# Layer statistics of attention from centred table rows: residual on TensorE, squares and sum on ScalarE

**Profiler page.** The page is one execution under the profiler, slowest core; times in us unless marked ns, Lnnn a source line. Parts: engine busy times, 40 slices in busy tenths (PEclk is TensorE's granted clock), DMA queues, the critical chain, the costliest instruction groups (busy, mean ns, idle before and its releaser), DMA issues. The chain is left out here.

```text
span 2811.7 us, 54044 instructions
## 1 busy us (share of the span) xinstructions
PE 2242.3 (80%) x19601; PEld 1932.5 (69%) x19601; DVE 2373.2 (84%) x5891; ACT 934.7 (33%) x1755; POOL 1840.0 (65%) x1861
## 2 busy tenths in 40 slices
PE   0776766149999999999999999999999999998000
PEld 0555655138888888888888888888888888887000
DVE  9999999978888888888888888788888888887476
ACT  3455555142232323223222322233222322332254
POOL 2533341067777777777777777777777777776674
PEclk9757666569999999999999999999999999999555
DMA  4111110122222222222222222222222222221343
GB/s 123 33 26 25 25 28 14 34 71 52 54 59 59 54 56 61 51 54 59 59 51 54 59 59 51 54 59 59 51 54 59 59 51 54 60 59 36 111 121 95
DMA packets 185643, 158.37 MB, mean 56 GB/s; under 512 B 87184, under 2 KB 164416, under 8 KB 184032
## 3 DMA queue, kind: packets, MB, share of 16 engines
q1 hardware_dynamic: 109600, 115.42, 13.6%
q0 software_dynamic: 58464, 35.81, 8.5%
q10 hardware_dynamic: 17392, 4.35, 0.7%
HBM read 99.57 MB, written 55.87 MB: 55 GB/s over the span
## 5 line engine op out<-in xcount | busy, mean ns | idle before, releaser
L687 POOL DMA_INDIRECT key_b<-node_table,src_i x1568 | 1540.7, 983 | 478.2 <-issue 478.2
L804 PE MATMUL ps_sort<-piece,work 128*128 128x256 bf16 x12288 | 1406.6, 273 | 21.6 <-DVE work L1255 21.6
L804 PEld LDWEIGHTS ps_sort<-piece,work 128*128 128x128 bf16 x12288 | 1190.0, 98 | 196.6 <-issue 64.2
L982 ACT ACTIVATE ex<-expo 128x136 f32<-128x136 f32 x128 | 40.5, 316 | 1234.5 <-DVE expo L1334 1234.5
L665 POOL DMA_INDIRECT shared<-vocabulary_rows,ids x128 | 155.2, 1213 | 268.8 <-DVE X L1165 195.9
L1354 DVE TENSOR_TENSOR shared<-iota,shared 128x1024 bf16<-128x1024 bf16 x512 | 319.5, 682 | 0.0
L804 PE MATMUL ps_att<-piece,work 128*128 128x256 bf16 x2304 | 268.6, 274 | 0.0
L1272 DVE TENSOR_TENSOR shared<-ps_sort,low_mask 128x512 f32<-128x512 f32 x256 | 165.0, 686 | 113.4 <-PE ps_att L804 85.2
L1255 DVE TENSOR_SCALAR work<-near_code 128x640 bf16<-128x640 bf16 (+1 forms) x1024 | 255.5, 321 | 0.0
L804 PEld LDWEIGHTS ps_att<-piece,work 128*128 128x128 bf16 x2304 | 224.9, 98 | 26.3
L1095 DVE TENSOR_TENSOR key_a<-key_b 128x1024 f32<-128x1024 f32 (+1 forms) x180 | 191.8, 1111 | 1.5
(11 more groups left out here) (258 smaller groups left out, 2564.5 us busy)
## 6 DMA issues: line engine op xcount, KB each, us to landing
spare<-row_codes SPq DMA_DIRECT2D x96, 320.0 KB
slot_rows<-orow SPq DMA_DIRECT2D x128, 204.0 KB, 1.9
key_b<-node_table,src_i POOLq DMA_INDIRECT x1568
expert_rows<-y_out SPq DMA_DIRECT2D x64, 256.0 KB
big<-expert_rows SPq DMA_DIRECT2D x8, 2048.0 KB, 7.9
spare<-row_codes SPq DMA_DIRECT2D x32, 256.0 KB
vocabulary_rows<-big SPq DMA_DIRECT2D x4, 1088.0 KB
result<-shared ACTq DMA_DIRECT2D x8, 512.0 KB, 9.5
```

What stands on the lines that cost most here:

```text
L687: pool.indirect_dma_start(grow[:, i % GROW, c, :], None, table, bass.IndirectOffsetOnAxis(ap=gidx[:, i * CH + c:i * CH + c + 1], axis=0)). ...
L804: m = pe.matmul(ps_own[s][:, c, :] if c < 4 else ps_fifth[s], onehot[:, s, l, c * P:(c + 1) * P], piece[:, k, l, :, :].rearrange("p f l -> ...
```

**Timings so far.**

| what | value |
|---|---|
| time, median of 3 (lowest, highest) | 2811.53 us (2810.79, 2814.09) |
| the profiled execution: its time, its span | 2813.44 us, 2811.7 us |
| VectorE, TensorE, ScalarE, GpSimd busy over the span | 84%, 80%, 33%, 65% |
| granted TensorE clock from 150 to 250, 250 to 350, 350 to 450 us | 0.60, 0.67, 0.65 |
| first product of attention, last residual sum | 75.06 us, 496.15 us |
| ScalarE, 128x256 from PSUM (L924) | 384 ns |
| ScalarE, four normalisations of 64 elements (L919), one after the other | 1.43 us |
| ScalarE, a table load (L940, L912) | 1283 ns |
| VectorE waits for TensorE's turns (L1085) from 75 to 530 us | 10.8 us |
| TensorE waits for the sigmoids (L766) from 75 to 530 us | 45.1 us |

**Computes.**

```python
def _layernorm(x, axis=-1, eps=1e-05):
    m = jnp.mean(x, axis=axis, keepdims=True)
    v = jnp.var(x, axis=axis, keepdims=True)
    return (x - m) / jnp.sqrt(v + eps)

# x: 64 x 256 token numbers below 4360; W: 64 x 4360
h = jnp.where((x != 0)[..., None], jnp.take(W.T, x, axis=0), 0)
# attention, in each of 64 rows of 256 tokens, D = 64
a = _layernorm(h)
query = jnp.einsum('bnd,de->bne', a, q_weight)
att = jax.nn.sigmoid(jnp.einsum('bnd,bmd->bnm', query, a))
h = h + jnp.einsum('bnm,bmd->bnd', att, a)
# a graph attention over 262144 edges and 16384 self loops gates 4 experts, top 2
h = h + _ffn(_layernorm(h), W_gat, ..., edge_index)
```

**Patch.** The table's rows grow from 512 to 576 bytes: a mean (16 floats wide, of which the first is filled), the centred row and the normalised row, in either order in the two copies. TensorE adds the centred row to the values, by a product of the identity with the centred rows of two tiles that opens the accumulation, and the values are made in two halves with the transposition of the pair before between them. ScalarE squares the sum and copies it out ("middle"), adds the mean for the residual ("sum"), and normalises the centred copy by a scale alone. VectorE reduces the squares and takes the reciprocal; its residual sum, statistics and shift are gone. The next pair's scores wait for the middle, not for the sum. The diff, cut to its core:

```diff
+    MEAN_W = 16
+    VROW = 2 * D + MEAN_W
+    vtab = [nc.dram_tensor(f"vocabulary_rows{n}", [VOCAB, VROW], F32, kind="Internal").ap() for n in range(2)]
...
-        vrow = big[:, 0:(VB + 1) * 2 * D].rearrange("p (j f) -> p j f", f=2 * D)
-        vsq = big[:, 4608:4608 + (VB + 1) * D].rearrange("p (j f) -> p j f", f=D)
+        vrow = big[:, 0:(VB + 1) * (VROW + MEAN_W)].rearrange("p (j f) -> p j f", f=VROW + MEAN_W)
+        v_mid, v_row = vrow[:, :, MEAN_W:MEAN_W + D], vrow[:, :, VROW - D + MEAN_W:VROW + MEAN_W]
+        v_means = [vrow[:, :, a:a + MEAN_W] for a in (0, MEAN_W + D)]
+        vsq = big[:, 5632:5632 + (VB + 1) * D].rearrange("p (j f) -> p j f", f=D)
...
-        erow = shared[:, 0:RING * 4 * 2 * D].rearrange("p (r t f) -> p r t f", r=RING, t=4)
-        erow_q = shared[:, 0:RING * 4 * 2 * D].rearrange("p (r s q d) -> p r s q d", r=RING, s=2, q=4)
-        xnT = shared[:, 2048:2304]
-        qT = shared[:, 2304:2816].rearrange("p (n s t) -> p n s t", n=2, s=2)
-        att = shared[:, 2816:3840].rearrange("p (m f) -> p m f", m=2)
-        xn2 = shared[:, 3840:4096].rearrange("p (t d) -> p t d", d=D)
+        erow = shared[:, 0:RING * 4 * VROW].rearrange("p (r t f) -> p r t f", r=RING, t=4)
+        erow_pair = shared[:, 0:RING * 4 * VROW].rearrange("p (r s f) -> p r s f", r=RING, s=2)
+        e_norm = erow_pair[:, :, :, MEAN_W + D:MEAN_W + 3 * D]
+        e_third = erow_pair.rearrange("p r s (a b) -> p r s a b", a=3)
+        e_mid = [e_third[:, :, s, 0:3:2, MEAN_W:MEAN_W + D] for s in range(2)]
+        e_mean = [erow_pair[:, :, s, at:at + 1] for s in range(2) for at in (0, MEAN_W + 4 * D)]
+        xnT = shared[:, 2304:2560]
+        qT = shared[:, 2560:3072].rearrange("p (n s t) -> p n s t", n=2, s=2)
+        att = shared[:, 3072:4096].rearrange("p (m f) -> p m f", m=2)
+        xn2 = shared[:, 4096:4608].rearrange("p (r t d) -> p r t d", r=2, d=D)
+        x_sq = shared[:, 4608:4864].rearrange("p (t d) -> p t d", d=D)
...
-                                  ("normal", -1, 0.25), ("value", 0, 0.3), ("normalT", -1, 0.4), ("query", 1, 0.45),
-                                  ("normalC", -1, 0.47), ("queryT", 1, 0.55), ("sum", 0, 0.6), ("gat", -1, 0.62),
-                                  ("rows", -1, 0.7), ("root", 0, 0.75), ("scale", 0, 0.95)):
+                                  ("normal", -1, 0.25), ("value 0", 0, 0.3), ("normalT", -1, 0.34), ("normalC", -1, 0.36),
+                                  ("value 1", 0, 0.38), ("query", 1, 0.45), ("middle", 0, 0.48), ("gat", -1, 0.5),
+                                  ("queryT", 1, 0.55), ("sum", 0, 0.6), ("squares", 0, 0.66), ("rows", -1, 0.7),
+                                  ("root", 0, 0.75), ("scale", 0, 0.95)):
...
-            for m in range(2):
-                if m == 0:
-                    sp.wait_ge(vocab_zero, 1)
-                    sp.wait_ge(vocab_rest, 16)
+            for what, at in (("middle", (slice(0, D + MEAN_W), slice(D, VROW))), ("row", (slice(D + MEAN_W, VROW), slice(0, D)))):
+                if what == "middle":
+                    sp.wait_ge(vocab_centred, 1)
+                    sp.wait_ge(vocab_mean, 1)
+                    of = (slice(0, D + MEAN_W), slice(MEAN_W, D + 2 * MEAN_W))
                 else:
                     sp.wait_ge(vocab_done, 1)
+                    of = (slice(D + 2 * MEAN_W, VROW + MEAN_W), slice(D + 2 * MEAN_W, VROW + MEAN_W))
                 for n in range(2):
-                    half, to = slice(m * D, (m + 1) * D), slice((m ^ n) * D, ((m ^ n) + 1) * D)
-                    sp.dma_start(vtab[n][0:VB * P, to].rearrange("(p j) f -> p j f", j=VB), vrow[:, 0:VB, half]
+                    sp.dma_start(vtab[n][0:VB * P, at[n]].rearrange("(p j) f -> p j f", j=VB), vrow[:, 0:VB, of[n]]
                                  ).then_inc(vocab_out, 16)
-                    sp.dma_start(vtab[n][VB * P:VOCAB, to], vrow[0:VREST, VB, half]).then_inc(vocab_out, 16)
+                    sp.dma_start(vtab[n][VB * P:VOCAB, at[n]], vrow[0:VREST, VB, of[n]]).then_inc(vocab_out, 16)
...
                 if what == "score":
                     pe.wait_ge(q_ready, n + 1)
                     if n >= 1:
-                        pe.wait_ge(sum_ready, n)
+                        pe.wait_ge(mid_ready, n)
                     for s in range(2):
                         for m in range(2):
                             half = slice(m * D, (m + 1) * D)
@@ -758,22 +772,26 @@
                                              qT[half, :, s, :], start=True, stop=True)
                             if s == 1:
                                 last.then_inc(score_mm, 1)
-                if what == "value":
-                    pe.wait_ge(att_ready, 2 * n + 2)
-                    for s in range(2):
-                        for k in range(2):
-                            for m in range(2):
-                                last = pe.matmul(ps_value[:, (2 * s + k) * D:(2 * s + k + 1) * D],
-                                                 att[:, m, (2 * s + k) * P:(2 * s + k + 1) * P],
-                                                 erow_q[:, n % RING, s, 1 + m, :], start=(m == 0), stop=(m == 1))
-                    last.then_inc(value_mm, 1)
+                if what in ("value 0", "value 1"):
+                    s = int(what[-1])
+                    if s == 0:
+                        pe.wait_ge(att_ready, 2 * n + 2)
+                    pe.matmul(ps_value[:, 2 * s * D:(2 * s + 2) * D], ident_f[:, :], e_mid[s][:, n % RING, :, :],
+                              start=True, stop=False)
+                    for k in range(2):
+                        for m in range(2):
+                            last = pe.matmul(ps_value[:, (2 * s + k) * D:(2 * s + k + 1) * D],
+                                             att[:, m, (2 * s + k) * P:(2 * s + k + 1) * P],
+                                             e_norm[:, n % RING, s, m * D:(m + 1) * D], start=False, stop=(k == 1 and m == 1))
+                    if s == 1:
+                        last.then_inc(value_mm, 1)
...
+                if what == "middle":
+                    act.wait_ge(value_mm, n + 1)
+                    act.activation(x_sq.rearrange("p t d -> p (t d)"), ps_value[:, 0:4 * D], ACT.Square).then_inc(square_ready, 1)
+                    if n >= 2:
+                        act.wait_ge(norm2_mm, n - 1)
+                    act.activation(xn2[:, n % 2, :, :].rearrange("p t d -> p (t d)"), ps_value[:, 0:4 * D], ACT.Copy).then_inc(mid_ready, 1)
+                if what == "sum":
+                    act.wait_ge(mid_ready, n + 1)
+                    for c in range(4):
+                        m = act.activation(X[:, 4 * n + c, :], xn2[:, n % 2, c, :], ACT.Identity, bias=e_mean[c][:, n % RING, :])
+                    m.then_inc(sum_ready, 1)
                 if what == "frontT":
                     act.wait_ge(norm_mm, n + 1)
                     act.activation(xnT, ps_front[:, 0:2 * P], ACT.Copy).then_inc(normT_ready, 1)
                 if what == "normal":
                     act.wait_ge(scale_ready, n + 1)
                     for c in range(4):
-                        m = act.activation(xn2[:, c, :], X[:, 4 * n + c, :], ACT.Identity, scale=rstd[:, c:c + 1],
-                                           bias=shift[:, c:c + 1])
+                        m = act.activation(xn2[:, n % 2, c, :], xn2[:, n % 2, c, :], ACT.Copy, scale=rstd[:, c:c + 1])
...
-                    act.activation(std[:, :], mv[:, :, 1], ACT.Sqrt, bias=eps[:, 0:1]).then_inc(std_ready, 1)
+                    act.activation(std[:, :], var[:, :], ACT.Sqrt, bias=eps[:, 0:1], scale=1.0 / D).then_inc(std_ready, 1)
...
+                    dve.wait_ge(means_blank, 2)
+                    V.tensor_scalar(vrow[:, :, 0:D + MEAN_W + 1:D + MEAN_W], vsum[:, 0, :].unsqueeze(2).broadcast_to([P, VB + 1, 2]),
+                                    1.0 / D, None, ALU.mult).then_inc(vocab_mean, 1)
...
-                if what == "sum":
-                    dve.wait_ge(value_mm, n + 1)
-                    V.tensor_tensor(X[:, 4 * n:4 * n + 4, :].rearrange("p (s m) d -> p s m d", s=2),
-                                    erow_q[:, n % RING, :, 0:4:3, :],
-                                    ps_value[:, 0:4 * D].rearrange("p (s m d) -> p s m d", s=2, m=2), ALU.add
-                                    ).then_inc(sum_ready, 1)
-                    dve.wait_ge(sum_ready, n + 1)
-                    for q in range(4):
-                        m = V.bn_stats(stats[:, q, :], X[:, 4 * n + q, :])
-                    a.step(m)
-                    for q in range(4):
-                        m = V.bn_aggr(mv[:, q, :], stats[:, q, :])
-                    m.then_inc(var_ready, 1)
+                if what == "squares":
+                    dve.wait_ge(square_ready, n + 1)
+                    if n >= 1:
+                        dve.wait_ge(std_ready, n)
```

(44 more changed lines are left out.)

**After the run.** About level: a run takes 0.45% less time than it did.

The changed kernel takes 2799.56 us (median of 6 runs, 2797.68 to 2802.23), the kernel before 2813.41 us in the same comparison (6 runs): a ratio of 0.9955, 95% interval 0.9945 to 0.9965. That is 13.9 us faster, where 28 us had been forecast. The profiled execution's span went from 2811.7 to 2797.7 us. VectorE's clearing of endT, right behind the sort, starts at 555.40 us instead of 567.59, so 12.2 of the 14.0 us were gained ahead of the edge loop. The last 1.8 us lie behind the sort and are not taken apart here.

The account below looks back on a forecast made before the run. VectorE was taken to set the pace; 1.7 us a pair over 32 pairs is 55 us, but the ScalarE-TensorE chain would hold beats near 12.3 us, so about half, 28 us, is gained: 2783 us, range 2758 to 2808.

Parts of the forecast that it names:

- VectorE sets the pace: Where the change acts, VectorE was taken as the pacing engine: busy 96.89 us from 250 to 350 us, filled by the sort.
- 1.7 us a pair, 55 us, come off VectorE: VectorE per attention pair: about 2.06 us of residual, statistics and shift go, a 0.35 us reduction comes; 32 pairs.
- Half of the relief is lost to the chain: ScalarE and TensorE, working in a chain, nearly take over the pace: about 28 of the 55 us is gained.
- Which links are the chain, 11.8 us in sum: Sigmoids through value products, middle, query copy, sum, rows, root and two 1.28 us table loads to next sigmoid: about 11.8 us.
- now and then: TensorE's turns of 3 us and waits for VectorE were to come occasionally on top of the 11.8 us chain.
- the four adds of the mean at 1.45 us: ScalarE's adds of the mean (about 0.36 us each), counted as a 1.45 us link of the chain.
- Beats of 12.3 us: Beats, about 13.1 us before, would fall to near 12.3 us; VectorE's relief alone would give 11.4.
- The longer table rows cost little: The table's longer rows were to cost little, as GpSimd waits for buffers anyway; no size given.

**Why the prediction had the direction and the chain right, and the sizes wrong.**

The main cause of the outcome: the change took 36 us off VectorE, which sets the pace until the sort ends, and 24 us of them came back as waits of VectorE, for TensorE's turns (11.4 to 21.5 us), for the root (0.6 to 10.1) and for the squares (4.7, where the residual sum had waited 0.2). The waits come from a chain in which ScalarE and TensorE work one behind the other in every pair: sigmoids, value products, copy, root with its table loads, next sigmoids. It had run just behind VectorE, and the change lengthened it: without the identity products that it put on TensorE the changed kernel took 2787.4 us, 12.2 us less. 2813.4 us became 2799.6 us.

- **VectorE sets the pace.** Right for the kernel before. With both table loads of a pair taken out (the root computed without Sqrt), which shortens ScalarE's part by 2.57 us a pair, it took 2813.4 us, unchanged.
- **1.7 us a pair, 55 us, come off VectorE.** This is the step that failed first: the term was mis-sized, 36 us were measured. The prediction multiplied mean durations by counts (4 x 214, 4 x 157 ns), but consecutive small operations overlap: the four statistics take 0.61 us and the four aggregations 0.38 us in the timeline. With the reduction at 0.41 us (0.35 estimated) the net is 1.15 us a pair, and the two traces give 1.13: the sort ended 12.2 us earlier with 24.1 us more waits. The Trainium skill (VectorE: DVE Perf Modes, Two Vector instructions with no wait between them) lets only a "held" instruction wait until every earlier one has finished; the trace agrees that the others start sooner, one statistic every 0.13 us ((0.61 - 0.214) / 3) at 214 ns each.
- **Half of the relief is lost to the chain.** The mechanism was right and the loss undersized: 24 of 36 us is two thirds. Half of 36 us would have left a gain of 18 us, so most of the miss from 28 us is the relief, and the rest the larger loss. With the table loads taken out of the changed kernel it took 2780.3 us, 19.3 us less, and VectorE's waits fell from 36.3 to 18.1 us with not one of its instructions changed. The granted clock rose from 0.72 to 0.76 with it, so how much of this is the loads alone is open.
- **Which links are the chain, 11.8 us in sum.** Partly wrong; the terms as listed add up to 11.7 us. One pair of the kernel after, at 299.61 us, took 13.43 us from its sigmoids to the next: beside the links, ScalarE waited 1.16 us for the query and 0.75 us for the next scores, which stood behind a turn. The prediction put such waits at "now and then" without a size. It counted the four adds of the mean at 1.45 us; they take 1.05 us and mostly fill a wait of ScalarE for the projection. Moved to another place on ScalarE they made the kernel slower, 2806.8 us, with ScalarE's wait for the projection up from 4.7 to 31.3 us. Of what the change added, TensorE's part was shown to count: the 12.2 us of the identity products. The Square and the Copy on ScalarE were not tested alone.
- **Beats of 12.3 us.** Before they were (496.15 - 86.9) / 31 = 13.2 us, from the first to the last residual sum; after, (484.21 - 87.4) / 31 = 12.8 us from the first to the last of ScalarE's squares.
- **How much of the loss is the change's own work.** The larger part. With VectorE's statistics and shift left out of the kernel before, 38 us of VectorE's work, it took 2783.6 us: 29.5 us gained for about the relief that the change bought 13.9 us with. Even there 10.5 us came back as waits, partly because the statistics had filled time in which TensorE made a turn: one such wait was 1.09 us with them and 2.90 us without.
- **Order or length.** With VectorE's reciprocal one sort step later its 10.1 us of waiting for the root vanished and 7.7 us came up at the turns and the squares: 2797.3 us. The waits mostly moved (33.9 us in all, 36.3 before this). Where the turns stand in the order of the engines was not varied, and five turns behind attention products hold 13.9 of the 21.5 us, so a better place for them stays an open rival for part of the loss; without the table loads the longest wait for a turn fell from 3.6 to 1.7 us with the order unchanged.
- **The longer table rows cost little.** The traces agree: the first product of attention starts at 75.6 us instead of 75.06, and GpSimd waits 203.2 us for buffers.

**What to carry to other kernels.**

Work moved off the pacing engine earns its net time, read from merged stretches of the timeline and not from mean times count, less what it adds to the chain that runs just behind. Before moving it, test how far behind that chain is: shorten it alone (no effect here, 2813.4 us, so it was not yet the limit) and relieve the pacing engine alone (29.5 us gained for 38 us of relief, so it was close behind). An engine's idle time is free only where the moved work fits into it: the four adds sat in such a wait, the identity products behind one did not.

**What was unexpected of the hardware.**

- A table load costs only its own 1283 ns here: it starts at 309.39 us, the root at 310.69. The Trainium skill (ScalarE: Activation LUTs, What ACT_TABLE_LOAD costs) adds about 1380 ns of drain to each switch; no trace here shows that, and the measurement decides.
- Four adds with a bias from a column take 1.05 us together at 337 ns each. The same section of the Trainium skill has consecutive instructions overlap by about 93 ns, and the trace agrees: (4 x 337 - 1050) / 3 = 99 ns.
- The same eight value products took 1.81 us at 303.57 and 1.00 us at 314.50, in a kernel whose granted clock averaged 0.76 from 250 to 350 us: nearly the ratio of TensorE's two levels (1.2 and 2.4 GHz). TensorE had idled 3.01 us for the sigmoids before the first products of the slow pair, and 0.80 us before those of the quick one. With sixteen value products in a pair that is 1.6 us (2 x 0.81). No run held the clock fixed, so how much of the 24 us hangs on it stays open.
